# Routed slot tiles that run on over the whole batch, and weighted result rows scattered to token order

**Profiler page.** How to read it: one execution, slowest core, us unless ns; L and a number is a source line. 1 busy time by engine, 2 the same in 40 slices (tenths; PEclk the granted TensorE clock), 3 DMA queues, 4 the chain that set the end, 5 groups by cost and what they waited for, 6 DMA issues and landing times.

```text
span 287.9 us, 8010 instructions
## 1 busy us (share of the span) xinstructions
PE 229.9 (80%) x2436; PEld 209.0 (73%) x2436; DVE 175.5 (61%) x716; ACT 150.2 (52%) x340; POOL 166.8 (58%) x189
## 2 busy tenths in 40 slices
PE   0477779696849658999997998999999999999600
PEld 0476569696748548888886897888888999898600
DVE  1799998879897876864684621214543645354720
ACT  2158796999663036796757444555444543543100
POOL 3877353476777792304777770047777707777460
PEclk9999798969987995999999999999999999999955
DMA  7995000010113213232555454446636443454120
GB/s 227 418 375 197 3 0 1 2 46 31 47 48 110 73 40 83 66 93 75 154 157 162 121 150 113 127 121 167 175 106 176 130 143 84 108 134 141 46 80 37
DMA packets 38808, 32.87 MB, mean 114 GB/s; under 512 B 4977, under 2 KB 33905, under 8 KB 38385
## 3 DMA queue, kind: packets, MB, share of 16 engines
q1 hardware_dynamic: 34240, 22.56, 25.1%
q0 software_dynamic: 4096, 8.40, 10.7%
q10 hardware_dynamic: 434, 1.41, 1.3%
HBM read 17.14 MB, written 15.20 MB: 112 GB/s over the span
## 4 chain that ended last, share of the span: by engine, by line
PE 57%; DVE 13%; POOL 9%; issue 7%; DMA 6%; SPq 3%; ACT 2%; POOLq 0%; DVEq 0%; ACTq 0%
PE y_ps L1032 16%; POOL h_rows L455 8%; PE up_ps L1000 6%; PE gate_ps L1000 4%; PE tr_ps L975 4%; PE up_ps L1002 3%; PE gate_ps L1002 3%; PE up_ps L1001 3%; PE gate_ps L1001 3%; DMA x_all<-in_x 2%; DVE xn L634 2%; PE bank_t L911 2%; PE bank_p L882 2%; PE bank_s L872 2%; PE bank_p L900 2%
## 5 line engine op out<-in xcount | busy, mean ns | idle before, releaser
L469 POOL DMA_INDIRECT g_sb<-y_rows,y_pos x64 | 60.8, 949 | 45.9 <-DMA y_rows<-y_sb 23.9
L825 DVE SCALAR_TENSOR_TENSOR hid<-up_ps,silu 128x512 f32<-128x512 f32 x60 | 41.1, 690 | 68.5 <-PE y_ps L1032 34.3
L455 POOL DMA_INDIRECT h_rows<-h_tok,pos x64 | 63.3, 989 | 31.7 <-issue 18.8
L1032 PE MATMUL y_ps<-w_down,hid 128*128 (+1 forms) x480 | 67.7, 285 | 4.0 <-DVE x_all L832 3.5
L1032 PEld LDWEIGHTS y_ps<-w_down,hid 128*128 128x128 f32 x480 | 59.0, 193 | 9.1 <-issue 5.1
L593 ACT ACTIVATE silu<-gate_ps 128x512 f32<-128x512 f32 x60 | 35.9, 598 | 37.3 <-PE gate_ps L1002 21.2
L1000 PE MATMUL up_ps<-h_rt,w_hi 128*128 128x128 f16 x176 | 37.2, 219 | 0.8 <-DVE hid L825 0.6
L1001 PE MATMUL up_ps<-h_rt,w_hi 128*128 128x128 f16 x176 | 37.3, 220 | 0.0
L1002 PE MATMUL up_ps<-h_rt,w_lo 128*128 128x128 f16 x176 | 37.2, 219 | 0.0
L1000 PE MATMUL gate_ps<-h_rt,w_hi 128*128 128x128 f16 x176 | 35.2, 222 | 0.5 <-ACT silu L593 0.5
L1002 PE MATMUL gate_ps<-h_rt,w_lo 128*128 128x128 f16 x176 | 35.0, 221 | 0.0
(11 more groups left out here) (139 smaller groups left out, 512.0 us busy)
## 6 DMA issues: line engine op xcount, KB each, us to landing
h_slot<-h_rows SPq DMA_DIRECT2D x88, 64.0 KB
y_rows<-y_sb SPq DMA_DIRECT2D x44, 128.0 KB
x_all<-in_x SPq DMA_DIRECT2D x8, 256.0 KB, 7.9
w_f<-in_w_gu SPq DMA_DIRECT2D x2, 1024.0 KB, 11.1
out<-x_all SPq DMA_DIRECT2D x8, 256.0 KB
h_rows<-zeros SPq DMA_DIRECT2D x3, 512.0 KB
h_rows<-zeros SPq DMA_DIRECT2D x24, 64.0 KB
ctxT<-in_ctx_t ACTq DMA_DIRECT2D x2, 616.0 KB, 6.5
```

The lines of the kernel that those rows point to most:

```text
L455: pool.indirect_dma_start(out=h_rows[k][:, :], out_offset=bass.IndirectOffsetOnAxis(ap=pos[:, g, i, t:t + 1], axis=0), in_=h_tok[:, g * T ...
L469: pool.indirect_dma_start(out=g_sb[:, b % NG, i, :], out_offset=None, in_=y_rows[k][:, :], in_offset=bass.IndirectOffsetOnAxis(ap=y_pos[:, ...
L825: dve.scalar_tensor_tensor(out=hid[:, u % NS, :], in0=up_ps[u % 2][:, :], scalar=GU_SCALE, in1=silu[:, u % NS, :], op0=ALU.mult, op1=ALU.m ...
L1032: ins = pe.matmul(y_ps[:, cols(i)], hid[:, u % NS, at:at + P], w, start=c == 0, stop=c == 1)
```

**Starting point.**

| what | value |
|---|---|
| time, median of 3 runs | 288.45 us (288.04 to 290.13) |
| profiled execution, its own time | 289.95 us |
| profiled execution, its span | 287.9 us |
| TensorE busy | 229.9 us (80%) |
| VectorE busy | 175.5 us (61%) |
| GpSimd busy | 166.8 us (58%) |
| ScalarE busy | 150.2 us (52%) |
| row scatter (h_rows), median from issue to landing | 2.2 us |
| DMA, mean over the span | 114 GB/s, 32.87 MB |

**Computes.**

```python
x = hidden_states.reshape(-1, h)                     # 4096 tokens, h = 128, D = 256, E = 8, K = 2
scores = softmax(x @ gate_w)
topk_w, topk_idx = top_k(scores, K)
topk_w = topk_w / (sum(topk_w) + 1e-20)
w_per_expert = einsum('nke,nk->ne', one_hot(topk_idx, E), topk_w)
y = zeros_like(x)
for e in range(E):
    hid = silu(x @ w_gate[e]) * (x @ w_up[e])
    y = y + w_per_expert[:, e:e + 1] * (hid @ w_down[e])
shared = silu(x @ ws_gate) * (x @ ws_up) @ ws_down
return y + shared                                    # then x + tanh(g_ffn) * that
```

**Modification.** The three chunks with their own regions become one set of regions for the whole batch and five stages (2, 2, 2, 1 and 1 groups). A stage before the last works a fixed number of tiles that are surely full (8, 16, 16, 8); what is partly filled stays for later, and the last stage takes the remaining 24 tiles. A counter for each expert (`taken`) tells how many of its tiles are done. There are 72 tiles, 36 pairs. A scattered row carries two words more: the place of the result row in token order, and its weight; a DMA on the chip copies the group's rows, so that each of the two picks has its own. ScalarE multiplies the result by the weight when it moves it from PSUM, with two instructions for a pair instead of one copy. GpSimd scatters the result rows of each pair to token order (72 indirect DMAs); there are no gathers. After the last of those, y_tok (4 MB) is loaded back in 8 loads of 512 KB, with two VectorE instructions for a group; as before each group is stored by one DMA. The buffers for the first four of these loads are w_f32, which is free by then. The order of all engines is written anew: the shared units all come before R15, and `down` is split in two halves (dn, dm) that follow the next pair's gate.

```diff
+        "cp:0 cp:1 cp:2 cp:3 ld:0 ld:1 ld:2 ld:3 ld:4 ld:5 ld:6 ld:7 ld:8 cp:4 cp:5 ld:9 ld:10 ld:11 cp:6 "
+        "ld:12 cp:7 ld:13 ld:14 ld:15 ld:16 pads:0 ld:17 ld:18 ld:19 ld:20 ld:21 ld:22 ld:23 ld:24 ld:25 "
+        "ld:26 ld:27 ld:28 ld:29 ld:30 ld:31 ld:32 ld:33 ld:34 ld:35 yl:0 yl:1 yl:2 yl:3 out:0 yl:4 out:1 "
+        "yl:5 out:2 yl:6 out:3 yl:7 out:4 out:5 out:6 out:7"
     ),
     "POOL": (
...
+        "px:0 px:1 sh:0 sh:1 px:2 px:3 px:4 px:5 px:6 px:7 sh:2 sh:3 sh:4 pp:0 ph:0 sh:5 sh:6 pp:1 ph:1 "
+        "sh:7 pp:2 ph:2 s0:0 s1:0 s2:0 pp:3 s3:0 ph:3 s0:1 s1:1 s2:1 s3:1 s0:2 s1:2 s2:2 s3:2 pp:4 s0:3 "
+        "s1:3 s2:3 s3:3 pp:5 ph:4 ys:0 ph:5 pp:6 ys:1 ys:2 ph:6 ys:3 pp:7 ys:4 s0:4 s1:4 s2:4 s3:4 s0:5 "
+        "s1:5 s2:5 s3:5 s0:6 s1:6 s2:6 s3:6 ph:7 ys:5 ys:6 ys:7 ys:8 ys:9 ys:10 s0:7 ys:11 ys:12 s1:7 s2:7 "
+        "s3:7 ys:13 ys:14 ys:15 ys:16 ys:17 ys:18 ys:19 ys:20 ys:21 ys:22 ys:23 ys:24 ys:25 ys:26 ys:27 "
+        "ys:28 ys:29 ys:30 ys:31 ys:32 ys:33 ys:34 ys:35"
...
+        "hi:R24 hi:R25 hi:R26 hi:R27 hi:R28 hi:R29 hi:R30 hi:R31 hi:R32 hi:R33 hi:R34 hi:R35 co:0 co:1 co:2 "
+        "co:3 co:4 co:5 co:6 co:7"
...
+        "ga:R33 dn:R32 dm:R32 up:R33 tn:35 ga:R34 dn:R33 dm:R33 up:R34 ga:R35 dn:R34 dm:R34 up:R35 dn:R35 "
+        "dm:R35"
...
-CHUNKS = ((0, 4), (4, 7), (7, 8))
+TAIL_I, TAIL_W = 128, 129
+ROW = 130
+CHUNKS = ((0, 2), (2, 4), (4, 6), (6, 7), (7, 8))
 
 
 def flamingo_gated_layer(nc, x, ctx_t, w_t, small, bias, w_gu, w_dn, out):
@@ -108,15 +107,15 @@
     TE = T * E
     N_SMALL = small.shape[1]
 
-    chunk_tokens = [(hi - lo) * TH for lo, hi in CHUNKS]
-    region = [c + P for c in chunk_tokens]
-    n_tiles = [2 * c // P + E - 1 + (2 * c // P + E - 1) % 2 for c in chunk_tokens]
+    region = B * P + P
+    full_tiles = [2 * hi * TH // P - E for _, hi in CHUNKS[:-1]]
+    ends = full_tiles + [2 * B + E]
+    n_tiles = [n - m for n, m in zip(ends, [0] + full_tiles)]
     pairs = [n // 2 for n in n_tiles]
     NK = len(CHUNKS)
     first_pair = [sum(pairs[:k]) for k in range(NK)]
     N_PAIRS = sum(pairs)
     J = max(n_tiles)
-    M = max(hi - lo for lo, hi in CHUNKS)
...
-        h_rows = [nc.dram_tensor(f"h_rows{k}", [E * (r + P), 2 * H], F16) for k, r in enumerate(region)]
-        y_rows = [nc.dram_tensor(f"y_rows{k}", [n * P, H], F32) for k, n in enumerate(n_tiles)]
+        h_rows = nc.dram_tensor("h_rows", [E * (region + P), ROW], I32)
...
-        NH, NR, NS, NY, NG = 4, 3, 3, 4, 4
-        h_slot = sb("h_slot", [P, NH, 2, 2 * H], F16)
+        tab_pad = sb("tab_pad", [1, E], I32)
+        pad_sb = sb("pad_sb", [P, 2 * E, ROW], I32)
+
+        NH, NR, NS, NY, NF = 8, 3, 3, 4, 4
+        h_slot = sb("h_slot", [P, NH, 2, ROW], I32)
         h_rt = sb("h_rt", [P, NR, 2, 2 * P], F16)
         silu = sb("silu", [P, NS, 512])
...
+        def row_f16(g):
+            return row_sb[:, g % NT, 0, :, 0:H].bitcast(F16)
+
+        def y_group(g):
+            return w_f32[:, 2 * (g % NF):2 * (g % NF) + 2, :].rearrange("p k (t h) -> p (k t) h", h=H)
+
+        def y_scattered_of(q):
+            return y_scattered[q % NY], 32 * (q // NY + 1)
 
...
+            def copy_rows(g):
+                sp.wait_ge(h_lo_ready, g + 1)
+                if g >= NT:
+                    sp.wait_ge(scattered[g - NT], 16 * 2 * T)
+                sp.dma_start(row_sb[:, g % NT, 1, :, 0:H], row_sb[:, g % NT, 0, :, 0:H]).then_inc(row_copied[g % NT], 16)
 
             def load_slots(q):
                 k = chunk_of_pair(q)
                 j = 2 * (q - first_pair[k])
                 if j == 0:
-                    sp.wait_ge(scattered[k], 16 * 2 * T * (CHUNKS[k][1] - CHUNKS[k][0]))
-                    sp.wait_ge(padded[k], 16 * (E + 1))
+                    sp.wait_ge(tab_ready, k + 1)
+                    for g in range(*CHUNKS[k]):
+                        sp.wait_ge(scattered[g], 16 * 2 * T)
+                    if k == NK - 1:
+                        sp.wait_ge(padded, 16 * (E + 1))
                 _, rows[q] = nc.values_load_multi_w_load_instructions(
                     tab_row[0:1, k, j:j + 2], engines=[mybir.EngineType.SP], min_val=0,
-                    max_val=E * region[k] + (E - 1) * P,
+                    max_val=E * region + (E - 1) * P,
                     skip_runtime_bounds_check_because="the table is built from counts that bound it")
                 if q >= NH:
-                    sp.wait_ge(tr_in_ps, q - NH + 1)
+                    n_sem, n_at = y_scattered_of(q - NH)
+                    sp.wait_ge(n_sem, n_at)
                 for i in range(2):
-                    sp.dma_start(h_slot[:, q % NH, i, :], h_rows[k][bass.ds(rows[q][i], P), :]).then_inc(h_landed[q % NH], 16)
-
-            def store_y(q):
-                k = chunk_of_pair(q)
-                sp.wait_ge(y_copied, q + 1)
-                j = 2 * (q - first_pair[k])
-                sp.dma_start(y_rows[k][j * P:(j + 2) * P, :].rearrange("(i p) h -> p i h", p=P),
-                             y_sb[:, q % NY, :, :]).then_inc(y_stored[q % NY], 16)
+                    sp.dma_start(h_slot[:, q % NH, i, :], h_rows[bass.ds(rows[q][i], P), :]).then_inc(h_landed[q % NH], 16)
+
+            def load_y(g):
+                if g == 0:
+                    for i in range(NY):
+                        sp.wait_ge(y_scattered[i], 32 * len(range(i, N_PAIRS, NY)))
+                if g >= NF:
+                    sp.wait_ge(out_ready, g - NF + 1)
+                sp.dma_start(y_group(g), y_tok[0:2 * B * P, :].rearrange("(p r) h -> p r h", p=P)[:, g * 2 * T:(g + 1) * 2 * T, :],
+                             ).then_inc(y_back[g % NF], 16)
...
+            def places(g):
+                if g >= NT:
+                    pool.wait_ge(scattered[g - NT], 16 * 2 * T)
+                pool.iota(row_sb[:, g % NT, :, :, TAIL_I:TAIL_I + 1], pattern=[[T, 2], [1, T], [1, 1]], base=g * 2 * T,
+                          channel_multiplier=2 * B).then_inc(places_in_row, 1)
+
+            def scatter(g, n):
+                if n == 0:
                     pool.wait_ge(pos_ready, g + 1)
                     pool.wait_ge(h_lo_ready, g + 1)
+                    pool.wait_ge(weights_in_row, g + 1)
+                    pool.wait_ge(places_in_row, g + 1)
+                i = n // 2
+                if n == 2:
+                    pool.wait_ge(row_copied[g % NT], 16 * (g // NT + 1))
+                for t in range(n % 2 * 2, n % 2 * 2 + 2):
+                    pool.indirect_dma_start(
+                        out=h_rows[:, :], out_offset=bass.IndirectOffsetOnAxis(ap=pos[:, g, i, t:t + 1], axis=0),
+                        in_=row_sb[:, g % NT, i, t, :], in_offset=None).then_inc(scattered[g], 16)
+
+            def scatter_y(q):
+                pool.wait_ge(y_copied, q + 1)
                 for i in range(2):
                     pool.indirect_dma_start(
-                        out=h_rows[k][:, :], out_offset=bass.IndirectOffsetOnAxis(ap=pos[:, g, i, t:t + 1], axis=0),
-                        in_=h_tok[:, g * T + t, :], in_offset=None).then_inc(scattered[k], 16)
-
-            def gather(b):
-                k = chunk_of(b // T)
-                if b == CHUNKS[k][0] * T:
-                    pool.wait_ge(y_pos_ready, k + 1)
-                    for i in range(NY):
-                        last = first_pair[k] + pairs[k]
-                        pool.wait_ge(y_stored[i], 16 * len(range(i, last, NY)))
-                if b >= NG:
-                    pool.wait_ge(g_used, b - NG + 1)
-                for i in range(2):
-                    pool.indirect_dma_start(
-                        out=g_sb[:, b % NG, i, :], out_offset=None, in_=y_rows[k][:, :],
-                        in_offset=bass.IndirectOffsetOnAxis(ap=y_pos[:, b // T, i, b % T:b % T + 1], axis=0),
-                    ).then_inc(g_landed[b % NG], 16)
+                        out=y_tok[:, :],
+                        out_offset=bass.IndirectOffsetOnAxis(ap=h_slot[:, q % NH, i, TAIL_I:TAIL_I + 1], axis=0),
+                        in_=y_sb[:, q % NY, i, :], in_offset=None).then_inc(y_scattered[q % NY], 16)
...
-                        act.wait_ge(y_stored[q % NY], 16 * (q // NY))
-                    act.copy(y_sb[:, q % NY, :, :].rearrange("p a h -> p (a h)"), y_ps[:, 0:2 * H]).then_inc(y_copied, 1)
+                        n_sem, n_at = y_scattered_of(q - NY)
+                        act.wait_ge(n_sem, n_at)
+                    for j in range(2):
+                        ins = act.mul(y_sb[:, q % NY, j, :], y_ps[:, cols(j)],
+                                      h_slot[:, q % NH, j, TAIL_W:TAIL_W + 1].bitcast(F32))
+                    ins.then_inc(y_copied, 1)
...
+                if k < NK - 1:
+                    link(dve.tensor_tensor(room[:, :], new_f[:, :], cend[:, :], ALU.subtract))
+                    link(dve.scalar_tensor_tensor(out=room[:, :], in0=room[:, :], scalar=float(n), in1=new_f[:, :],
+                                                  op0=ALU.add, op1=ALU.min))
```

(224 more changed lines are left out.)

18 lines of the change are left out of this document (6 added, 12 removed), and 99 rows, old and new, of the table PLAN.

**Effect.** New time over old: 0.968, so faster.

| | before | after |
|---|---|---|
| time, median | 288.26 us | 279.74 us (278.01 to 280.39) |
| ratio, 95% interval | | 0.968 [0.962, 0.974] |
| span of the profiled execution | 287.9 us | 278.2 us |
| TensorE busy | 229.9 us | 199.7 us |
| TensorE's last down ends | 272.2 us | 252.9 us |

The change makes the kernel 3.2% faster by the ratio. TensorE ends 19.3 us earlier, and the tail behind it is 9.6 us longer.

The account below looks back on a forecast made before the run. It took TensorE to bound the kernel before from 140 to 272 us; after, TensorE ends near 247 us and GpSimd issues its last result scatter at 252 us. Adding 22 us gave 274 us of span, about 275 us of time, between 265 and 288.

Parts of the forecast that it names:

- Eight pairs fewer at 3.1 us each take 25 us off TensorE: In TensorE's full stretch: 8 of 44 pairs go, 25 us less, so TensorE would end near 247 us.
- Finer stages let routed pairs fill gaps before 110 us and bring a few microseconds more: Before 110 us: routed pairs fill some of the gaps, estimated to be worth a few microseconds beyond the 25 us.
- GpSimd can't finish before 248 us; last result scatter at 252: On GpSimd: scatters and small work last until about 248 us, waits for routing come on top; last issue at 252 us.
- the sum over GpSimd's work: On GpSimd: 136 scatters at 1.26 us take 171 us, from 57 us at the earliest, with some 20 us of small work.
- A tail of 22 us behind the last scatter: From the last result scatter's issue at 252 us to the end: landing, bytes and final part, 22 us in all.
- 2 us of landing: At the tail's start: landing of the last result scatter takes about 2 us.
- 16 us for the bytes: In the tail: 4.2 MB back and 2.1 MB out at 375 to 418 GB/s take 16 us, combines under them.
- 4 of the 5.9 us that followed the last combine before: At the tail's end: the end after the last combine keeps its 5.9 us, part already in the 16 us.

**Why the prediction was right in its direction and 5 us off in its size.**

The main cause: 36 routed pairs instead of 44. The changed kernel with eight pairs worked a second time, 44 in all, took 22.8 us more (span 301.0 against 278.2 us). Everything else in the change costs 13.1 us (span 301.0 us for the new structure with 44 pairs, against 287.9 us for the kernel before), and the difference, 9.7 us, is the gain. Of the 13.1 us, 9.3 us are the longer tail and 3.8 us a later end of TensorE.

- **Eight pairs fewer at 3.1 us each take 25 us off TensorE.** Right in mechanism, slightly large: 23 us, as a pair takes 2.7 to 2.9 us in the new order. That TensorE binds from one pair to the next there held: with eight more pairs its last down moved from 252.9 to 275.9 us.
- **Finer stages let routed pairs fill gaps before 110 us and bring a few microseconds more.** This step failed. The routed pairs start 16 us earlier (first transposed pair copied at 93 us, before at 109), but the gaps come back later: from 140 to 220 us TensorE is busy for 70.0 us of 80, before for 76.6. With as many pairs as before (44) TensorE works 7 us less (223.0 against 229.9 us busy) and still ends 3.8 us later. The early pairs are fed by GpSimd's row scatters, which run one behind the other from 77 to 108 us on the chain that ended last; no run took these out, so what they cost stays open. One later gap was traced: SyncE issues its DMAs in order, the eight pad stores wait for the last count (3.3 us of idle queue) and take 4.5 us of issue, and slots that did not need them stood behind them, so TensorE waited 4.1 us. With the pads moved behind seven loads that gap went and one of 5.3 us came 33 us later, before the last stage. The Trainium skill, in DMA: Bandwidth & Descriptors, section Issuing engines are not separate DMA queues, says that issuing from several engines saves only the sequencer's time for the issue. The trace puts that time at 0.56 us for each pad store, and all eight stood on the path here, behind the wait; issuing them from another engine was not tried. The other gaps, for shared units waiting for ScalarE's silu and for slots, are seen in the waits (6.7 and 8.7 us in all) and were not separated.
- **GpSimd can't finish before 248 us; last result scatter at 252.** The last was issued at 255.1 us, 3 us late, and not because GpSimd was full: it came 2.2 us behind the end of TensorE's last down, and from 215 us on GpSimd waited 9.1 us for results. With half of the result scatters left out (45 us less work) the time was 279.9 us, the same within the noise. So the sum over GpSimd's work did not set the end; its row scatters before 110 us may still have delayed it, as said above.
- **A tail of 22 us behind the last scatter.** Measured 23.1 us (255.1 to 278.2), and that the sum came so close is luck. It had 2 us of landing, 16 us for the bytes, and 4 of the 5.9 us that followed the last combine before. The bytes took 20.8 us: the rate was 303 GB/s in the mean and 351 GB/s in the best slice, not 375 to 418 as in the input loads. The end behind the last combine took 2.4 us and was already in those 20.8. So one term was 5 us too small and another 4 us too large. DMA does bind the tail, but lightly: with one eighth of the load back the kernel took 275.6 instead of 280.0 us, its tail from the first load on 15.9 instead of 20.8 us, and then the combines (16 of 0.73 us, back to back) bound it. The Trainium skill, in DMA: Bandwidth & Descriptors, section Specifications, has 435 GB/s as the fabric's ceiling and about 358 GB/s as a core's share of HBM. The 351 GB/s of the best slice lies just under the lower of them, while the 407 GB/s of an input slice in the same trace lies above it, so the trace does not show that the lower figure is the limit.

So the direction, the price of the pairs and the range (265 to 288 us) held; the gain from filled gaps, GpSimd as what sets the last scatter, and the terms of the tail did not. The 4.7 us between 275 and 279.7 us are the late scatter (3 us, from a TensorE end at 252.9 instead of 247 us) and a tail about 1 us longer; the rest is the difference of span and time.

What the prediction did not ask: whether fewer pairs need the new structure. The old structure with its pairs cut to 36 had a span of 273.4 us in its single run, 4.8 us less than the change. That run leaves out tiles that may hold rows, so it is a price and no kernel to use, but it shows that the gain is the pairs', and that scattering results to token order and loading them back gives part of it away. It also showed what would have limited fewer pairs there: 64 gathers at 1.25 us, for which VectorE waited 27.8 us (10.1 us with 44 pairs).

**What to carry to other kernels.**

Price padding by the unit: a tile that may be partly filled costs what a full one does, and cutting the number of stages that round up paid 2.85 us a pair here. When partial results that could be combined along the way are collected to be combined at the end, the whole load back, the combines and the stores move behind the last matmul; that cost 9 us here, and combines alone would still need 11.7 us. An in-order DMA queue with one waiting issue holds back all that follow: look at what stands behind the wait, and at what the move will delay next. And when work is taken off a busy engine to test whether it binds, take it where the chain that ended last crosses that engine: here half of the result scatters went, and the chain ran along the row scatters.

**What the runs showed of the hardware that I had not expected.**

- From 127 to 215 us GpSimd had next to no gap (66.2 us busy and 19.3 us of issue in 88 us), with each indirect DMA at 1.26 us. Leaving out 36 result scatters, 45 us of work over the whole kernel, left the time as it was within the noise: much of the idle time that it won went into waits for results.
- Executions differ in the granted clock of TensorE between 40 and 110 us: 0.88 and 0.98 in the profile of the changed kernel, 0.79 and 0.83 in that of the kernel with the small load back, whose work up to there is the same. With the lower clock the first routed pair came 3 to 4 us later.
- A routed pair took 3.1 us in the kernel before and 2.7 us after, with TensorE busy throughout in both. DMA was busy 0.53 of the time from 180 to 220 us before, and 0.27 from 215 to 250 us after; the order of gate, down and up changed as well, so whether it is one of these or something else stays open.
